# Reordering two passes over a 4096 x 4096 adjacency matrix: pair order, norm batches, first load places

## Chip, cores and metric

One NeuronCore of one Trainium2 chip. The metric is the device time of one execution in microseconds (us), the median of several runs.

## What is computed

A graph layer with attention, a layer norm, a second layer that weights each row's last 100 neighbours by powers of one half, and a second layer norm, for N = 4096 nodes and D = 64 features. `adj` holds zeros and ones (about two ones in a row).

```python
aggregated = x @ W_obj + b_obj + A.T @ (x @ W_nobj + b_nobj) + r @ W_rel + b_rel
scores = (x @ Wa_w[:d] + (r @ Wa_w[d:]).T + Wa_b) * A          # 4096 x 4096
attention = softmax(scores, axis=1)
x = layernorm(x + x @ W_skip + b_skip + einsum('ij,ik->ik', attention, aggregated))
rank = cumsum(adj != 0, axis=1); deg = rank[:, -1:]; k = minimum(deg, 100)
pos = rank - (deg - k)
w = mask * where(pos > 0, 0.5 ** (k - pos), 0)
out = layernorm(x + w @ (x @ weight) + bias)
```

## The kernel before

**Pass 1** (lines 777 to 812) reads `adj` in 32 units of 2 MB (4 tiles of 128 rows by 1024 columns), from the last rows and columns to the first. For each of the 128 tiles TensorE makes the score sums in a PSUM bank `zb` (L796), VectorE multiplies them by the tile and takes the row maximum in one instruction (L585), GpSimd negates the maximum (`neg_max`, L347), ScalarE takes the exponential with its row sum (L454), and TensorE adds the tile's share of A.T @ y into `acc` (24 matmuls, L806; y is held as three bf16 parts). SyncE issues a unit's load when the unit four before it has been read (L255 to L258), as `area_a` has four unit places. `combine` (L629) adds `acc` to the rows.

**Pass 2** (lines 866 to 887) reads `adj_t` in panels. A *pair* (k, m) is block k of 127 rows (32 blocks, and block 0 of 32 rows) by 1024 columns m (0 to 3): a load of 512 KB, for k = 0 of 128 KB. For a given m, block k needs the counts that block k+1 left: that is a *chain*, and there are four. A pair goes through these steps:

- `count` on TensorE (L824): 4 matmuls, two tiles, into one of three banks `vb`; they give the number of neighbours further on.
- ScalarE `Relu` (L495), one instruction a tile, which writes the bits of a bf16 power of two into a ring of 16 tiles.
- VectorE copies row 0 of both tiles (L712, `carried`) into row 0 of the panel of the chain's next pair. It waits for that panel's load to have landed.
- `products` on TensorE (L840): 6 matmuls into `acc`, issued `lag(j)` pairs after the count.

The panels lie in 31 places: 15 in `ahead`, 16 in `area_a`. SyncE issues load j once pair j-31 has been counted (L262 to L270). Loads, counts, Relus and copies all follow `PAIR_ORDER`, a list made at the top of the file. Before, it is a wave: chain m runs m blocks behind chain 0, so the list starts (32,0), (32,1), (31,0), (32,2), (31,1), (30,0) and ends (2,3), (1,2), (0,1), (1,3), (0,2), (0,3). In the middle three other pairs lie between a pair and its chain's next.

**Norm batches.** The rows of x for the products come in 8 batches of 512 rows. GpSimd makes y and its square (`begin_batch`, L358 to L362), VectorE the variance (`sum_batch`, L615, L616), GpSimd the power -1/2 (`invert_root`, L368), VectorE one Newton step (`polish_batch`, L621 to L623), GpSimd the normalised rows (L373) and their three bf16 parts (`split_x1`, L382 to L388). TensorE moves the parts to the block's rows (`shift`, L855), where it waits for `x1_parted`; VectorE saves them as `parts` (L656). Tables of tile numbers say at which tile of pass 2 a batch is summed (`SUMMED_AT`), polished and shifted.

**End.** When chain m is through, ScalarE saves its sums (`save_sums`, L476), TensorE multiplies them by the second weight (`multiply_sums`, L863), and the second norm follows on VectorE and GpSimd (`last_a` L666, `last_square` L418, `last_b` L615, `last_c` L679 to L684), strictly in the order of m; then the store.

Of the kernel before, what the change touches and what calls it, by code (L numbers as in the profile page):

```python
# [7 lines left out]
N, D, P = 4096, 64, 128  # L8
# [37 lines left out]
STEPS = NB + PAIRS - 1  # L46
PAIR_ORDER = [(NB - 1 - (s - m), m) for s in range(STEPS) for m in reversed(range(PAIRS)) if 0 <= s - m < NB]
# [8 lines left out]
def lag(j):  # L56

    return 6 if j < 17 else max(2, min(5, 5 - (j - 119) // 3))
# [37 lines left out]
LAST_UNITS = (GROUPS - 1) * UNITS * GT + GT  # L96

TAKE_AT = [next((j for j in range(len(PAIR_ORDER)) if used_by(j) > PAIR_AT[0, m]), len(PAIR_ORDER)) for m in range(PAIRS)]


def build(nc, xr_t_in, adj, adj_t, w_in, vecs_in, w_l1_in, out):
# [4 lines left out]
    with es:  # L106
# [54 lines left out]
        a_loaded = [sem(f"a_loaded{q}") for q in range(UNITS)]  # L161
        at_loaded = [sem(f"at_loaded{i}") for i in range(SLOTS)]
# [4 lines left out]
        z_ready, scored, max_ready, exped = sem("z_ready"), sem("scored"), sem("max_ready"), sem("exped")  # L167
# [3 lines left out]
        inv_ready, polished = sem("inv_ready"), sem("polished")  # L171
# [43 lines left out]

        def panel(j):
# [14 lines left out]
        def last_sums(m):  # L231

            return scores[:, m % 2, QB * D:2 * QB * D]
# [15 lines left out]
        def _(sp):  # L249
# [3 lines left out]
            for g in range(GROUPS):  # L253
                for u, q in enumerate(reversed(range(UNITS))):
                    if g:  # L255
                        sp.wait_ge(unit_read, (g - 1) * UNITS + u + 1)
                        sp.wait_ge(scored, ((g - 1) * UNITS + u + 1) * GT)
                    sp.dma_start(area_a[:, :, unit_cols(q)], adj_v[:, GROUPS - 1 - g, :, q * QC:(q + 1) * QC]).then_inc(a_loaded[q], 16)  # L258
# [18 lines left out]
        def _(pool):  # L277
# [71 lines left out]
            def begin_batch(m):  # L349
# [9 lines left out]
                yield  # L359
                link(nc.gpsimd.tensor_tensor(y, y, base[:, rows, :], ALU.add))  # L360
                yield
                nc.gpsimd.tensor_tensor(tmp_b[:, at, :], y, y, ALU.mult).then_inc(squared, 1)  # L362
                yield

            def invert_root(m):
                at = batch_at(m)
                pool.wait_ge(var_ready, m + 1)
                nc.gpsimd.tensor_tensor(ln_of(m)[:, 2, at], ln_of(m)[:, 1, at], power[:, at], ALU.pow).then_inc(inv_ready, 1)  # L368

            def normalise(m):  # L370
                at = batch_at(m)
                pool.wait_ge(polished, m + 1)
# [3 lines left out]
            def split_x1(m):  # L376
# [6 lines left out]
                yield  # L383
                link(nc.gpsimd.tensor_tensor(rest[:, :, :], x1[:, rows, :], hi, ALU.subtract))  # L384
                yield
                link(nc.gpsimd.tensor_copy(mid, rest[:, :, :]))  # L386
                yield
                nc.gpsimd.tensor_tensor(lo, rest[:, :, :], mid, ALU.subtract).then_inc(x1_parted, 1)  # L388
                yield

            work = chain(*(split_y(g) for g in range(2, GROUPS)), add_biases())
            first = begin_batch(0)
            for n in range(GROUPS * UNITS * GT):
                neg_max(n)
                next(work, None)
                if LAST_UNITS + 2 <= n < LAST_UNITS + 5:
                    next(first)
                if n == LAST_UNITS + 6:
                    invert_root(0)
                if n == LAST_UNITS + 8:  # L400
                    normalise(0)
                    split = split_x1(0)
                if n >= LAST_UNITS + 9:
                    next(split, None)
            for _ in split:
                pass
            for m in range(1, BATCHES):
                for _ in begin_batch(m):
                    pass
                invert_root(m)  # L410
                normalise(m)
                for _ in split_x1(m):
                    pass
# [20 lines left out]
        def _(act):  # L434
# [16 lines left out]
            def exps(g, q, t):  # L451
                n = (g * UNITS + UNITS - 1 - q) * GT + t
                act.wait_ge(max_ready, n + 1)
# [14 lines left out]
            share_exp(1)  # L468

            nc.scalar.activation(ln[:, 0, 4, :], power[:, :], ACT.Sqrt, scale=-1.0)  # L470

            def save_sums(m):
                act.wait_ge(w_used, PAIR_AT[0, m] + 1)
                if m >= 2:
                    act.wait_ge(sums_multiplied, m - 1)
# [12 lines left out]
            for n in range(TOTAL):  # L488
# [7 lines left out]
                for m in range(2):  # L496
                    if n == 2 * TAKE_AT[m] + 1:
# [430 lines left out]
```

## Time and profile before

| | us |
|---|---|
| median of 3 runs (380.1 to 381.92) | 380.94 |
| the profiled execution | 381.52 |
| its span, first to last instruction | 379.7 |
| busy in the span: PE, PEld, ACT, DVE, POOL | 335.5, 208.5, 321.1, 292.9, 129.2 |
| pass 1 up to the last exponential | about 190 |
| pass 2 from the first to the last Relu | about 191 to 364 |

PE is TensorE, PEld its weight loads, ACT ScalarE, DVE VectorE, POOL GpSimd, SP SyncE. `L712` is line 712 of the kernel. A wait is put down to what ended it. Matmuls are pipelined, so a busy PE is no PE at its peak. PEclk 1.00 is TensorE at 2.4 GHz, 0.50 at 1.2 GHz.

### The profile page before, as it was taken

To read this page: it belongs to the slowest core of one execution; us is meant where nothing else is said; L and a number is where in the kernel's file an instruction comes from. 1 tells how busy PE (TensorE), PEld (TensorE's weight loads), DVE (VectorE), ACT (ScalarE), POOL (GpSimd) and SP (SyncE) were. 2 spreads that over 40 slices of the span, in tenths; PEclk is the share of its full clock that TensorE was granted. 3 is DMA by queue.
4 is the path that set the end of the run, shared out by engine and by line. 5 is a ranking of instruction groups with operands and counts; after the bars stand their busy time and mean duration, and the time that the engine had idled before them with its cause. 6 is when DMAs were issued, how large, how long until landed. Compare 5 with 4: busy or idle time off the path is not lost.

```text
span 379.7 us, 12327 instructions
## 1 busy us (share of the span) xinstructions
PE 335.5 (88%) x4872; PEld 208.5 (55%) x4872; DVE 292.9 (77%) x556; ACT 321.1 (85%) x554; POOL 129.2 (34%) x275
## 2 busy tenths in 40 slices
PE   3989999998999997999678989898989989899970
PEld 3967877776777775777423444343434444344440
DVE  3788998998899897999766767676776767666365
ACT  1669998999899898899896989898999989899840
POOL 5715679111111111113536261607062433200042
PEclk9999999999999999999958999999999999999995
DMA  7998999999999999999999999999999999994013
GB/s 288 413 408 306 375 411 409 406 407 408 408 407 410 406 408 405 407 407 409 404 411 409 407 409 408 408 408 409 410 409 407 410 406 410 407 359 145 2 28 83
DMA packets 40744, 139.01 MB, mean 366 GB/s; under 512 B 6896, under 2 KB 7280, under 8 KB 40688
## 3 DMA queue, kind: packets, MB, share of 16 engines
q1 hardware_dynamic: 40400, 138.00, 92.5%
q8 instruction: 39, 0.64, 0.7%
q10 hardware_dynamic: 288, 0.23, 0.2%
q14 instruction: 17, 0.14, 0.1%
HBM read 137.17 MB, written 1.05 MB: 364 GB/s over the span
## 4 chain that ended last, share of the span: by engine, by line
PE 41%; issue 14%; DMA 13%; DVE 11%; ACT 11%; POOL 10%; SPq 0%; DVEq 0%; ACTq 0%; POOLq 0%
PE acc L806 14%; DMA area_a<-in_adj 12%; ACT area_z L495 9%; PE zb L796 9%; PE acc L840 6%; PE zb L824 6%; DVE scores L585 4%; PE zb L766 3%; POOL ln L368 3%; POOL rest L384 2%; DVE ahead L712 1%; POOL x_split L386 1%; PE zb L855 1%; POOL x_split L382 1%; DMA ahead<-in_xr_t 1%
## 5 line engine op out<-in xcount | busy, mean ns | idle before, releaser
L495 ACT ACTIVATE area_z<-zb,floor 128x512 uint16<-128x512 f32 x264 | 155.1, 732 | 16.7 <-PE zb L824 16.5
L454 ACT ACTIVATE scores<-scores,negmax 128x1024 f32<-128x1024 f32 x128 | 146.5, 1146 | 15.0 <-POOL negmax L347 14.3
L585 DVE CUSTOM_DVE_ANT_0 scores<-area_a,zb 128x1024 f32<-128x1024 f32 x128 | 149.1, 1217 | 11.6 <-PE zb L796 8.1
L806 PEld LDWEIGHTS acc<-parts,area_a 128*128 128x128 bf16 x3072 | 107.9, 98 | 38.1 <-issue 7.2
L806 PE MATMUL acc<-parts,area_a 128*128 128x64 bf16 x3072 | 112.9, 193 | 6.1 <-issue 5.6
L840 PE MATMUL acc<-area_z,parts 128*64 128x512 bf16 x792 | 107.1, 380 | 0.0
L796 PE MATMUL zb<-area_z 128*128 128x512 bf16 x256 | 76.6, 380 | 6.4 <-DMA area_a<-in_adj 3.6
L712 DVE COPY ahead<-area_z 1x1024 uint16<-1x1024 uint16 x64 | 50.1, 784 | 32.2 <-ACT area_z L495 32.1
L712 DVE COPY area_a<-area_z 1x1024 uint16<-1x1024 uint16 x64 | 49.4, 774 | 23.9 <-ACT area_z L495 23.6
L347 POOL TENSOR_SCALAR negmax<-top 128x1 f32<-128x1 f32 x128 | 26.8, 210 | 115.0 <-DVE top L585 114.9
L840 PEld LDWEIGHTS acc<-area_z,parts 128*64 128x64 bf16 x792 | 44.4, 109 | 33.2 <-issue 1.5
L824 PE MATMUL zb<-ahead,rank 128*64 128x512 bf16 (+1 forms) x272 | 46.5, 416 | 4.7 <-ACT area_z L495 3.5
L824 PE MATMUL zb<-area_a,rank 128*64 128x512 bf16 x256 | 41.1, 395 | 0.0
L368 POOL TENSOR_TENSOR ln<-ln,power 128x4 f32<-128x4 f32 x8 | 13.2, 1655 | 61.4 <-DVE ln L616 61.4
L824 PEld LDWEIGHTS zb<-ahead,rank 128*64 128x64 bf16 (+1 forms) x272 | 14.4, 110 | 31.2 <-ACT area_z L495 23.2
L824 PEld LDWEIGHTS zb<-area_a,rank 128*64 128x64 bf16 x256 | 13.6, 108 | 22.6 <-ACT area_z L495 15.4
L454 ACT ACTIVATION_READ_ACCUMULATOR scores<-scores,negmax 128x1 f32 x128 | 23.8, 186 | 0.0
L796 PEld LDWEIGHTS zb<-area_z 128*128 128x128 bf16 x256 | 16.1, 98 | 8.7 <-DMA area_a<-in_adj 6.2
L766 PE MATMUL zb<-w_all,ahead 128*128 128x194 f32 x64 | 13.4, 373 | 5.8 <-DMA ahead<-in_xr_t 5.8
L418 POOL TENSOR_TENSOR scores<-scores 128x512 f32<-128x512 f32 x3 | 3.1, 1039 | 39.6 <-DVE scores L666 39.6
L855 PE MATMUL zb<-x_split,band 128*128 128x192 bf16 x64 | 8.8, 261 | 8.8 <-POOL x_split L388 7.7
L766 PEld LDWEIGHTS zb<-w_all,ahead 128*128 128x128 f32 x64 | 12.5, 221 | 6.0 <-issue 5.7
(88 smaller groups left out, 192.4 us busy)
## 6 DMA issues: line engine op xcount, KB each, us to landing
area_a<-in_adj SPq DMA_DIRECT2D x32, 2048.0 KB, 14.4
ahead<-in_adj_t SPq DMA_DIRECT2D x64, 512.0 KB, 15.7
area_a<-in_adj_t SPq DMA_DIRECT2D x64, 512.0 KB, 15.9
ahead<-in_xr_t SPq DMA_DIRECT2D x4, 512.0 KB, 5.7
out<-rows_kept SPq DMA_DIRECT2D x4, 256.0 KB, 2.6
ahead<-in_adj_t SPq DMA_DIRECT2D x4, 128.0 KB, 15.7
vecs<-in_vecs ACTq DMA_DIRECT2D x1, 161.0 KB, 3.0
w_all<-in_w SPq DMA_DIRECT2D x1, 97.0 KB, 2.8
```

Of the source, the lines that this page charges most:

```text
L347: nc.gpsimd.tensor_scalar(negmax[:, g * GT + t, q:q + 1], top[:, n % SC:n % SC + 1], -1.0, None, ALU.mult).then_inc(max_ready, 1)
L368: nc.gpsimd.tensor_tensor(ln_of(m)[:, 2, at], ln_of(m)[:, 1, at], power[:, at], ALU.pow).then_inc(inv_ready, 1)
L454: nc.scalar.activation(scores[:, n % SC, :], scores[:, n % SC, :], ACT.Exp, bias=negmax[:, g * GT + t, q:q + 1], accum_out=sums[:, g * GT ...
L495: nc.scalar.activation(weights[:, n % RING, :], vb[n % 3], ACT.Relu, bias=floor[:, first:first + 1]).then_inc(w_made, 1)
L585: nc.vector.tensor_tensor_reduce(out=scores[:, n % SC, :], in0=area_a[:, t, unit_cols(q)], in1=zb[n % 2][:, :], scale=1.0, scalar=-3.0e38, ...
L712: nc.vector.tensor_copy(upper_bits(panel(after)[0:1, :]), weights[0:1, 2 * j % RING:2 * j % RING + 2, :].rearrange("p a i -> p (a i)")).th ...
L766: last = mm(proj_bank(p)[:, t % 2, :], xr_t[:, t * P:(t + 1) * P], w_all[:, :], start=n % 2 == 0, stop=True, skip_group_check=True)
L796: last = mm(zb[n % 2][:, h * ZC:(h + 1) * ZC], z_rows[:, row * P:(row + 1) * P], z_cols[:, unit_cols(q, h * ZC, ZC)], start=True, stop=True)
L806: last = mm(acc[q][:, b * D:(b + 1) * D], upper(area_a[:, t, unit_cols(q, b * P, P)]), parts[:, row + 1, k * D:(k + 1) * D], start=g == 0 ...
L824: last = mm(vb[n % 3][half, :], rank[0:at + rows, int(first), half], upper(panel(j)[0:at + rows, n % 2 * ZC:(n % 2 + 1) * ZC]), start=True ...
L840: last = mm(sums_of(m)[h * D:(h + 1) * D, :], parts[:, k, i * D:(i + 1) * D], weights_bf[:, (2 * j + h) % RING, :], start=k == NB - 1 and ...
L855: last = mm(half_bank[3][:, j * 3 * D:(j + 1) * 3 * D], band[:, at:at + P], x1_split[:, b % 2, BT - 1 - t, :], start=j == 0 and part == 0, ...
```

## The change

- `PAIR_ORDER` is block by block: (32,0) to (32,3), (31,0) to (31,3), and so on to (0,0) to (0,3). Three other pairs lie between a pair and its chain's next throughout, at both ends too.
- `lag` is 3 pairs, and 2 for the last four; it was 6, then 5 down to 2.
- In pass 1 the first two units go into free places of `ahead`, so that six unit loads are issued at the start; from the seventh on, a load again waits for the unit four before it.
- GpSimd negates 116 of the 128 maxima; the last 12 are negated on VectorE (`late_max`), each after the next tile's maximum. Batches 0 and 1 are begun before the end of pass 1, and both are summed there.
- The Newton step moves to GpSimd (four small instructions in `invert_root`); `polish_batch` is gone. Batches 2 to 7 are summed 36 tiles before they are needed, not 30.
- ScalarE loads the table for the square root (L470) 40 tiles before the end of pass 2, not at its start; the exponential of the last shares comes after 4 Relus.
- `save_sums` has four places and no longer waits for earlier sums. All four chains end together, so the saves and multiplies of all four stand at the very end.
- `shift` does each matmul as two halves of 64 rows of output.

```diff
-STEPS = NB + PAIRS - 1
-PAIR_ORDER = [(NB - 1 - (s - m), m) for s in range(STEPS) for m in reversed(range(PAIRS)) if 0 <= s - m < NB]
+PAIR_ORDER = [(k, m) for k in reversed(range(NB)) for m in range(PAIRS)]
...
-    return 6 if j < 17 else max(2, min(5, 5 - (j - 119) // 3))
+    return 3 if j < TOTAL // 2 - PAIRS else 2
...
-SUMMED_AT = [None, 0] + [NEEDED_AT[m] - 30 for m in range(2, BATCHES)]
-POLISHED_AT = [None, 4] + [NEEDED_AT[m] - 24 for m in range(2, BATCHES)]
+SUMMED_AT = [None, None] + [NEEDED_AT[m] - 36 for m in range(2, BATCHES)]
...
-SHIFTED_AT = [2, 16] + [NEEDED_AT[m] - 14 for m in range(2, BATCHES)]
+SHIFTED_AT = [0, 14] + [NEEDED_AT[m] - 14 for m in range(2, BATCHES)]
...
+LATE = (GROUPS - 1) * UNITS * GT + GT
...
-                    if g:
+                    if g > 1 or g and q < UNITS - 2:
                         sp.wait_ge(unit_read, (g - 1) * UNITS + u + 1)
...
             def invert_root(m):
...
-                nc.gpsimd.tensor_tensor(ln_of(m)[:, 2, at], ln_of(m)[:, 1, at], power[:, at], ALU.pow).then_inc(inv_ready, 1)
+                link(nc.gpsimd.tensor_tensor(inv, var, power[:, at], ALU.pow))
+                link(nc.gpsimd.tensor_tensor(half, var, inv, ALU.mult))
+                link(nc.gpsimd.tensor_tensor(half, half, inv, ALU.mult))
+                link(nc.gpsimd.tensor_scalar(half, half, -0.5, 1.5, ALU.mult, ALU.add))
+                link(nc.gpsimd.tensor_tensor(inv, inv, half, ALU.mult))
...
+            def late_max(n):
...
+                dve.wait_ge(scored, n + 1)
+                nc.vector.tensor_scalar(negmax[:, g * GT + t, q:q + 1], top[:, n % SC:n % SC + 1], -1.0, None, ALU.mult).then_inc(late_max_ready, 1)
...
-            while done < len(PAIR_ORDER):
-                products(done)
-                done += 1
-            multiply_sums(2)
-            multiply_sums(3)
+            products(done)
+            multiply_sums(0)
+            products(done + 1)
+            for m in range(1, PAIRS):
+                multiply_sums(m)
```

How the order of instructions moves, at three places. First ScalarE where pass 1 ends (exponentials into `scores`) and pass 2 begins (Relus into `area_z`); L460 and L463 are the exponential of the shares. Before, and then with the change:

```order
L454 ACTIVATE scores,sums<-scores,negmax 128x1024 x24
L460 ACTIVATE share<-share 128x32
L470 ACT_TABLE_LOAD
L470 ACTIVATE ln<-power 128x8
L495 ACTIVATE area_z<-zb,floor 128x512 x258
```

```order
L457 ACTIVATE scores,sums<-scores,negmax 128x1024 x24
L493 ACTIVATE area_z<-zb,floor 128x512 x4
L463 ACTIVATE share<-share 128x32
L493 ACTIVATE area_z<-zb,floor 128x512 x221
L500 ACT_TABLE_LOAD
L500 ACTIVATE ln<-power 128x8
L493 ACTIVATE area_z<-zb,floor 128x512 x38
L474 ACTIVATE scores<-acc 128x512
L493 ACTIVATE area_z<-zb,floor 128x512
```

The table load and the root now stand behind 225 Relus, and the first save of sums (L474) before the last Relu.

Second GpSimd in pass 2, one norm batch from the square to the last bf16 part, before and with the change:

```order
L362 TENSOR_TENSOR tmp_b<-tmp_a 128x256
L368 TENSOR_TENSOR ln<-ln,power 128x4
L373 TENSOR_TENSOR rows_kept<-tmp_a,ln 128x4x64
L382 CAST x_split<-rows_kept 128x4x64
L384 TENSOR_TENSOR rest<-rows_kept,x_split 128x256
L386 CAST x_split<-rest 128x4x64
L388 TENSOR_TENSOR x_split<-rest,x_split 128x4x64
```

```order
L371 TENSOR_TENSOR tmp_b<-tmp_a 128x256
L378 TENSOR_TENSOR ln<-ln,power 128x4
L379 TENSOR_TENSOR ln<-ln 128x4
L380 TENSOR_TENSOR ln<-ln 128x4
L381 TENSOR_SCALAR ln<-ln 128x4
L382 TENSOR_TENSOR ln<-ln 128x4
L386 TENSOR_TENSOR rows_kept<-tmp_a,ln 128x4x64
L395 CAST x_split<-rows_kept 128x4x64
L396 TENSOR_TENSOR rest<-rows_kept,x_split 128x256
L397 CAST x_split<-rest 128x4x64
L398 TENSOR_TENSOR x_split<-rest,x_split 128x4x64
```

Four instructions of 4 elements a partition stand where GpSimd waited for VectorE.

Third SyncE's last loads (a 32x1024 load is a pair of block 0), before and with the change:

```order
L270 DMA area_a<-in_adj_t 128x1024 x16
L270 DMA ahead<-in_adj_t 128x1024
L270 DMA ahead<-in_adj_t 32x1024
L270 DMA ahead<-in_adj_t 128x1024 x2
L270 DMA ahead<-in_adj_t 32x1024
L270 DMA ahead<-in_adj_t 128x1024
L270 DMA ahead<-in_adj_t 32x1024 x2
```

```order
L281 DMA ahead<-in_adj_t 128x1024 x15
L281 DMA area_a<-in_adj_t 128x1024 x16
L281 DMA ahead<-in_adj_t 128x1024 x4
L281 DMA ahead<-in_adj_t 32x1024 x4
L284 DMA out<-rows_kept 128x8x64 x4
```

The four small loads, which were spread over the last seven, now come last together.

## Rows read from the trace of the kernel before

**Rows 1.** The page, sections 2 (40 slices of 9.5 us) and 3 (queues).

```profile
GB/s 288 413 408 306 375 411 409 406 407 408 408 407 410 406 408 405 407 407 409 404 411 409 407 409 408 408 408 409 410 409 407 410 406 410 407 359 145 2 28 83
q1 hardware_dynamic: 40400, 138.00, 92.5%
```

**Rows 2.** Windows: each engine's busy time, then PEclk, DMA share, GB/s.

```profile
201.20:336.00 134.80, 126.00 (x1108) 57.46 (x1106) 93.52 (x160) 121.85 (x209) 50.97 (x57) 1.00 1.03 408
348.00:350.00 2.00, 2.00 (x22) 1.00 (x18) 1.21 (x2) 2.00 (x4) 0.00 (x0) 1.00 0.08 31
...
28.00:34.00 6.00, 5.23 (x126) 4.23 (x125) 5.03 (x11) 5.12 (x10) 2.96 (x9) 1.00 0.77 266
34.00:46.00 12.00, 12.00 (x277) 9.40 (x274) 12.00 (x21) 12.00 (x23) 7.45 (x22) 1.00 0.99 372
...
188.50:191.90 3.40, 0.00 (x0) 0.00 (x0) 0.00 (x0) 3.37 (x8) 2.44 (x4) 0.87 1.02 408
191.00:201.20 10.20, 9.03 (x37) 2.90 (x39) 8.00 (x16) 8.53 (x16) 4.33 (x5) 0.50 1.02 407
```

**Rows 3.** Who waited for whom, whole span: us in total, times, longest.

```profile
ACT area_z L495 <- PE zb L824: 16.5, 20, 1.6
PEld zb L855 <- POOL x_split L388: 10.6, 6, 1.8
```

**Rows 4.** Groups by line, whole span: busy us, mean ns, idle before.

```profile
L495 ACT ACTIVATE area_z<-zb,floor 128x512 uint16<-128x512 f32 x264 | 155.1, 732 | 16.7 <-PE zb L824 16.5
L712 DVE COPY area_a<-area_z 1x1024 uint16<-1x1024 uint16 x64 | 49.4, 774 | 23.9 <-ACT area_z L495 23.6
L347 POOL TENSOR_SCALAR negmax<-top 128x1 f32<-128x1 f32 x128 | 26.8, 210 | 115.0 <-DVE top L585 114.9
```

**Rows 5.** Timeline of one norm batch in pass 2 (DVE, POOL, PE).

```profile
254.84 0.39 DVE L615 TENSOR_REDUCE ln<-tmp_b 128x4 f32<-128x256 f32 x1
...
255.51 1.77 POOL L368 TENSOR_TENSOR ln<-ln,power 128x4 f32<-128x4 f32 x1 [9.45 <-DVE ln L616]
259.67 0.61 POOL L373 TENSOR_TENSOR rows_kept<-tmp_a,ln 128x256 f32<-128x256 f32 x1 [2.39 <-DVE ln L623]
260.35 0.79 POOL L382 CAST x_split<-rows_kept 128x256 bf16<-128x256 f32 x1
...
264.07 0.51 PE L855 MATMUL zb<-x_split,band 128*128 128x192 bf16 x4 [1.28 <-POOL x_split L388]
```

**Rows 6.** Timeline where pass 1 ends and pass 2 begins.

```profile
186.11 0.40 POOL L382 CAST x_split<-rows_kept 128x256 bf16<-128x256 f32 x1
...
189.84 1.28 ACT L470 ACT_TABLE_LOAD   x1
...
191.25 2.40 ACT L495 ACTIVATE area_z<-zb,floor 128x512 uint16<-128x512 f32 x4
```

**Rows 7.** Timeline of SyncE's queue: issue of the fifth and the seventh unit load.

```profile
29.58 0.37 SPq L258 DMA_DIRECT2D area_a<-in_adj  x1
...
39.46 0.37 SPq L258 DMA_DIRECT2D area_a<-in_adj  x1
```

**Rows 8.** Timeline of the end of pass 2 and of the second norm.

```profile
360.52 0.64 PE L824 MATMUL zb<-ahead,rank 33*64 33x512 bf16 x4
360.63 0.69 DVE L666 TENSOR_TENSOR scores<-acc,rows_kept 128x512 f32<-128x512 f32 x1
360.98 1.26 ACT L495 ACTIVATE area_z<-zb,floor 128x512 uint16<-128x512 f32 x2 [1.04 <-PE zb L824]
...
362.13 0.60 ACT L476 ACTIVATE scores<-acc 128x512 f32<-128x512 f32 x1
...
363.19 1.16 PE L863 MATMUL acc<-w_l,scores 128*128 128x128 f32 x8
...
364.39 0.69 DVE L666 TENSOR_TENSOR scores<-acc,rows_kept 128x512 f32<-128x512 f32 x1 [1.02 <-PE acc L863]
...
375.98 0.69 DVE L684 TENSOR_TENSOR rows_kept<-scores,ln 128x512 f32<-128x512 f32 x1
```

More of the change, by code:

```diff
@@ L93 @@
 FILLS = [0] + [sum(len(fills(b)) for b in range(m + 1)) for m in range(BATCHES)]
-LAST_UNITS = (GROUPS - 1) * UNITS * GT + GT
-TAKE_AT = [next((j for j in range(len(PAIR_ORDER)) if used_by(j) > PAIR_AT[0, m]), len(PAIR_ORDER)) for m in range(PAIRS)]
+LATE = (GROUPS - 1) * UNITS * GT + GT
+FIRST_TILES = GROUPS * UNITS * GT
 def build(nc, xr_t_in, adj, adj_t, w_in, vecs_in, w_l1_in, out):
@@ L161, in build @@
         a_loaded = [sem(f"a_loaded{q}") for q in range(UNITS)]
+        ahead_loaded = [sem(f"ahead_loaded{u}") for u in range(2)]
         at_loaded = [sem(f"at_loaded{i}") for i in range(SLOTS)]
@@ L214, in z_bank, with unit_area, unit_loaded @@
             return acc[(2 * c + i) % BANKS][:, :].bitcast(bf16)[0:6, :]
+        def unit_area(g, q):
+            if g == 0 and q >= UNITS - 2:
+                at = 6 + GT * (UNITS - 1 - q)
+                return ahead[:, at:at + GT, :]
+            return area_a[:, :, unit_cols(q)]
+        def unit_loaded(g, q):
+            if q >= UNITS - 2:
+                return (a_loaded[q], g * 16) if g else (ahead_loaded[UNITS - 1 - q], 16)
+            return a_loaded[q], g * 16 + 16
         def panel(j):
@@ L495, in _ @@
                 nc.scalar.activation(weights[:, n % RING, :], vb[n % 3], ACT.Relu, bias=floor[:, first:first + 1]).then_inc(w_made, 1)
-                for m in range(2):
-                    if n == 2 * TAKE_AT[m] + 1:
-                        save_sums(m)
+                if n == 3:
+                    share_exp(1)
+                if n == TOTAL - 2:
+                    save_sums(0)
+                if n == TOTAL - 40:
+                    nc.scalar.activation(ln[:, 0, 4, :], power[:, :], ACT.Sqrt, scale=-1.0)
+            save_sums(1)
             save_sums(2)
@@ L696, in _ @@
             unit(g + 1, 3)
-            waiting = iter([None] * LAST_UNITS)
-            work = chain([None], combines([3]), islice(waiting, 3), sum_batch(0), waiting)
-            unit(g + 1, 2, extra=work)
-            unit(g + 1, 1, extra=work)
-            unit(g + 1, 0, extra=chain(combines([2]), polish_batch(0)), pace=3)
-            dve.wait_ge(max_ready, GROUPS * UNITS * GT)
-            for _ in paced(share_a(1)):
+            unit(g + 1, 2, extra=chain([None], combines([3])))
+            unit(g + 1, 1, extra=chain(sum_batch(0), sum_batch(1)))
+            unit(g + 1, 0)
+            late_max(FIRST_TILES - 1)
+            for _ in chain(paced(share_a(1)), combines([2, 1, 0])):
                 pass
-            jobs = [combines([1, 0])]
+            jobs = []
             for j, (k, m) in enumerate(PAIR_ORDER):
@@ L713, in _ @@
                 for b in range(BATCHES):
[L714 removed]
+                    if b >= 2 and j == SUMMED_AT[b] // 2:
                         jobs.append(sum_batch(b))
[L716 to L717 removed]
                     for i in range(len(fills(b))):
@@ L805, in unit @@
                         for k in range(3):
-                            last = mm(acc[q][:, b * D:(b + 1) * D], upper(area_a[:, t, unit_cols(q, b * P, P)]), parts[:, row + 1, k * D:(k + 1) * D],
+                            last = mm(acc[q][:, b * D:(b + 1) * D], upper(unit_area(g, q)[:, t, b * P:(b + 1) * P]), parts[:, row + 1, k * D:(k + 1) * D],
                                       start=g == 0 and b == 0 and t == 0 and k == 0, stop=True, skip_group_check=True)
@@ L854, in shift @@
                         at = P + down - part * P
-                        last = mm(half_bank[3][:, j * 3 * D:(j + 1) * 3 * D], band[:, at:at + P], x1_split[:, b % 2, BT - 1 - t, :],
-                                  start=j == 0 and part == 0, stop=True, skip_group_check=True)
+                        for half in (0, P // 2):
+                            last = mm(half_bank[3][half:half + P // 2, j * 3 * D:(j + 1) * 3 * D], band[:, at + half:at + half + P // 2],
+                                      x1_split[:, b % 2, BT - 1 - t, :], start=j == 0 and part == 0, stop=True, skip_group_check=True)
                 last.then_inc(shifted, 1)
```

81 lines of the change are left out of this document (30 added, 51 removed).

## Prediction

> **What bounds the kernel now.** I read the page's slices first. From slice 6 to slice 35 the loads run at 404 to 411 GB/s, in both passes alike [rows 1], and the windows say the same: 408 GB/s with every DMA engine busy from 201 to 336 us [rows 2]. So the loads are at a rate that doesn't depend on who uses them, and the 138 MB set a floor. They end at about 350.0 us: 31 GB/s are left in the last 2 us before it [rows 2]. Yet pair 130's count, a pair that had landed by then, starts at 360.52 [rows 8]. Pass 2 is some 11 us behind its loads at the end. The reader should see two clocks: loads, done at 350, and the work on them, which ends 11 us later and has a serial second norm of 16 us behind it.
>
> Why is the work late? ScalarE's Relus are busy 155.1 us for 264, so 0.587 us each and 1.17 a pair, but idle 16.7 us, nearly all behind the counts [rows 4]. The counts wait behind the shift: TensorE stands 10.6 us in six waits for GpSimd's parts of x [rows 3], one a batch for batches 2 to 7. The batch shown tells how: variance from 254.84, power, then 2.39 us in which GpSimd waits for VectorE's Newton step, then the parts, and the shift starts at 264.07, having waited 1.28 us (1.8 for its weights) [rows 3, 5]. That is 9.2 us where 9.2 - 1.8 = 7.4 were free.
>
> **The norm chain.** Summing 6 tiles (3 pairs) earlier frees 3 x 1.17 = 3.5 us: 10.9 in all. The chain loses the 2.39 us and gets four GpSimd instructions of 4 elements. No row has these; the nearest is the negated maximum, 210 ns [rows 4], with 0.07 between GpSimd's instructions (260.28 to 260.35 [rows 5]): 4 x 0.28 = 1.1 us. If each also has to wait for one of VectorE's copies (774 ns [rows 4]) it is 4.0. I take 1.1, since the 210 ns were measured beside a busy VectorE. The chain is then 7.9 us (at most 10.8) of 10.9, and the six waits go. The three Newton instructions leave VectorE, which counts nothing, as its copies wait for ScalarE [rows 4].
>
> The cast L382 takes 0.40 us with no copy beside it [rows 6] and 0.79 among the copies [rows 5]. The Trainium skill (SBUF — State Buffer, Summary: rules for kernel authors) speaks against moving small work to GpSimd here: beside certain VectorE instructions, the second of the two to start is blocked until the first is finished. By that rule the chain is the 10.8 above, and the sum is still the same; the 0.40 and 0.79 agree with it in direction.
>
> **Between the passes.** The table load and root (189.84 to 191.25 [rows 6]) leave the start, so the first Relu follows the last exponential at about 189.8. Twelve negations go to VectorE, some 0.2 us each if they are like GpSimd's 210 ns [rows 4]: nothing if its pauses for loads cover them, 2.5 if none does. I take 0.5, as only the last unit's four have no load behind them to wait for, and the loads' gain below gives that back. Late in pass 2 the table load and root cost 1.5, where ScalarE has time to spare. The exponential of the shares keeps its length and its engine; it counts nothing.
>
> **The pair order.** With three pairs between a chain's steps from the start, the wave's stalls at both ends go (they are the rest of the 16.7 us idle). Work alone, from 189.8: 155.1 + 3.5 + 1.5 + 0.6 (one save) = 160.7, so the last Relu would end at 350.5 us. The 3.5 are the 17 shifts: 0.51 us on TensorE each [rows 5], of which I count 0.2, the rest lying beside a Relu; in halves they are twice as many matmuls of half the columns of weights, two side by side as the counts are, so I leave them at that. A `lag` of 3 issues the same products earlier; the ring of 8 pairs covers it.
>
> **The six first places.** In 28 to 46 us the loads lose (408 - 266)/408 x 6 + (408 - 372)/408 x 12 = 2.1 + 1.1 = 3.2 us [rows 2], because the fifth unit is issued only at 29.58 [rows 7]. With the change the gap is met two units later: four units keep the engines busy to about 29.5 (the rate falls behind 28 us [rows 2]), six units 2 x 5.1 us longer (2 MB at 408 GB/s), to about 39.7, and the seventh is still issued when the third has been read, at 39.46 [rows 7], with the same latency behind it. So the gap is moved more than closed. I take 0.5 us gained, between 0 and 3.2.
>
> **The new end.** The loads set it. Last byte 350.0 - 0.5 = 349.5; four small loads of 0.32 come last, so (1,3) lands at 348.2. Then, in turn:
> - the copy of the carried row, which waits for that load: 0.8 [rows 4], 349.0;
> - count to second Relu, 360.52 to 362.24: 1.7 [rows 8], 350.7;
> - seven Relus to the one before the last: 7 x 0.587 = 4.1, 354.8;
> - the first save 0.6, and its multiply up to VectorE's add (363.19 to 364.39): 1.2 [rows 8], 356.7 with 0.05 between;
> - the second norm in order, first add to last product: 360.63 to 376.67 = 16.0, less the 1.0 for which the second add waited for a multiply (now done earlier) [rows 8]: 371.7;
> - store and end, 376.67 to 379.7: 3.0, 374.7.
>
> The norm of all four chains now lies behind the last pair; before, its first add ran at 360.63 while Relus still came [rows 8]. That gives back part of the gain. The profiled execution would be 374.7 + 1.8 = 376.5 against 381.5; it lies 0.6 above the median, so I forecast **375.9** against 380.94 (1.3% faster). A measurement can tell 0.5%, about 1.9 us. The work alone is ready 5.5 us before the loads let it (last Relu 350.5 against 354.8 + 1.2 = 356.0): stalls up to that cost nothing.
>
> **Rivals.**
> - A, the work does not catch up with the loads. TensorE is idle for 3.40 us between the passes, and from 191.0 to 201.2 the granted clock is 0.50, 1.2 GHz [rows 2]. With `lag` 3 the products fall into such a stretch, where before there were mostly counts. Price: between 1.7 us (what ScalarE idles in it now, 10.20 - 8.53) and 5.1 (half of it). One such stretch fits into the 5.5; with other stalls the end is 0.5 to 5 us later: 376 to 381, say 378.5.
> - B, slower than before: the half clock comes back in pass 2. Once the loads are the bound, TensorE pauses for each panel, which it does not do now; for it speak those 3.40 us, against it that in pass 1 the clock stayed at 1.00 through the load gap of 28 to 46 us [rows 2]. It decides from the third stretch of 10.2 us: 3 x 5.1 - 5.5 = 9.8 later, 385.7.
> - C, the load gap is closed: 3.2 instead of 0.5 gained, 373.2. For it speaks that 372 GB/s from 34 to 46 may be part of the same gap.
> - D, the norm chain is still waited for (Newton held up behind copies, over 10.9 us): six waits of 1.8 come back, 10.7 - 5.5 = 5.2 later, 381.1. The change then doesn't do what it says.
> - E, 408 GB/s is what the work asked for and no ceiling: then the end is the work's, 5.5 earlier, 370.4. Against it: full DMA engines and one rate in both passes. The Trainium skill (DMA: Bandwidth & Descriptors, Specifications) gives 435 GB/s for the fabric, by which the 138 MB take 317 us, an estimate, and E holds; its other figure, about 358 from HBM, would need 385 us, more than the span, and the measured 408 decides against that one.
>
> **Chances.** Forecast 0.60 (its own range 374 to 378), A 0.15, B 0.06, C 0.10, D 0.05, E 0.04. Range 372.5 to 380.0: it takes in C and most of A, and leaves out B, D and E. Faster by over 0.5% (below 379.0): forecast, C, E and some two fifths of A, 0.80; slower (above 382.8): B and a little of D, 0.07; between: 0.13.
>
> **What would show it.** Right: TensorE no longer waits for `x_split`; ScalarE's idle time in front of Relus moves to the last third of pass 2, and counts or VectorE's copies there wait for panels; the loads end at 349 to 350; about 20 us lie between the first save of sums and the end of the span. Wrong: loads still 8 us or more ahead of their counts at the end (A, B or D, told apart by PEclk and by waits on `x_split`), a DMA rate over 415 GB/s (E), or loads that end before 348 (C).

## The result, and the profile after

The changed kernel takes 378.07 us (median of 9 runs, 375.46 to 380.13) against 380.69 for the kernel before beside it: ratio 0.9924, 95% interval 0.9902 to 0.9946. That is 0.8% faster, 2.2 us above the forecast of 375.9 and inside the range. The profiled execution is the slowest of the nine, 380.13, with a span of 378.4; the forecast for it was 376.5 and 374.7. Of all the runs below one (light loads, 380.10 us) is slow, over 1.5% above the fastest of its kernel, and is left out of the table and of every comparison.

First the page's slices of 9.5 us, which answer to [rows 1].

```profile
GB/s 283 416 407 408 334 374 370 397 406 408 407 407 409 406 406 408 406 406 408 405 408 408 410 409 408 407 407 409 409 407 411 408 407 409 408 398 185 3 29 83
```

From the ninth slice to the 35th the rate is the same 405 to 411. The dip of [rows 1] (306, 375) is now 334, 374, 370, 397: later, longer and no smaller.

Next the waits over the whole span (us in total, times, longest), against [rows 3].

```profile
DVE area_a L719 <- DMA area_a<-in_adj_t: 17.1, 33, 1.2
DVE ahead L719 <- DMA ahead<-in_adj_t: 14.7, 25, 2.4
ACT area_z L493 <- PE zb L829: 8.9, 19, 1.8
```

TensorE's 10.6 us behind `x_split` are gone from the list. In their place VectorE's copy of the carried row waits 58 times for its panel: pass 2 now meets its loads, for the first time at 251.61 us. ScalarE's wait for counts fell from 16.5 to 8.9 us.

One norm batch on the timeline, against [rows 5].

```profile
248.49 0.39 DVE L628 TENSOR_REDUCE ln<-tmp_b 128x4 f32<-128x256 f32 x1
...
249.16 1.95 POOL L378 TENSOR_TENSOR ln<-ln,power 128x4 f32<-128x4 f32 x1 [7.15 <-DVE ln L629]
251.19 0.20 POOL L379 TENSOR_TENSOR ln<-ln 128x4 f32<-128x4 f32 x1
...
251.76 0.62 POOL L381 TENSOR_SCALAR ln<-ln 128x4 f32<-128x4 f32 x1
252.47 0.20 POOL L382 TENSOR_TENSOR ln<-ln 128x4 f32<-128x4 f32 x1
...
256.51 0.67 POOL L398 TENSOR_TENSOR x_split<-rest,x_split 128x256 bf16<-128x256 f32 x1
...
259.84 0.50 PE L861 MATMUL zb<-x_split,band 128*64 128x192 bf16 x8
```

From the variance at 248.49 to the last part at 257.18 it takes 8.7 us, and the shift starts 2.7 us later without a wait.

Between the passes, ScalarE's timeline at its first Relu, against [rows 6], and two windows (busy time of PE, PEld, DVE, ACT, POOL, then PEclk, DMA share, GB/s), against [rows 2].

```profile
190.35 1.82 ACT L493 ACTIVATE area_z<-zb,floor 128x512 uint16<-128x512 f32 x3
```

The windows:

```profile
188.50:191.90 3.40, 1.31 (x14) 0.50 (x10) 2.25 (x5) 3.40 (x7) 3.03 (x7) 1.00 1.03 410
193.00:196.40 3.40, 3.20 (x16) 1.34 (x16) 2.48 (x4) 2.51 (x5) 0.95 (x1) 0.50 1.03 410
```

The first Relu starts at 190.35 in place of 191.25. TensorE, which did nothing in the window from 188.5 to 191.9, is now busy for 1.31 us of it, and the half clock (1.2 GHz) that followed lasts 3.4 us in place of 10.2. In the second profile of the changed kernel (the first experiment below) it lasts 6.8 us; here are six of them:

```profile
191.00:197.00 6.00, 5.94 (x26) 2.20 (x26) 3.43 (x5) 5.08 (x10) 2.44 (x3) 0.50 1.02 408
```

Last, the end. The windows in which the loads run out:

```profile
336.00:340.00 4.00, 3.99 (x34) 2.01 (x34) 2.54 (x5) 4.00 (x7) 0.00 (x0) 1.00 1.04 406
340.00:344.00 4.00, 3.46 (x28) 1.63 (x24) 2.19 (x3) 3.56 (x7) 0.00 (x0) 1.00 0.83 258
344.00:348.00 4.00, 3.83 (x30) 1.92 (x30) 1.95 (x3) 3.69 (x7) 0.00 (x0) 1.00 0.63 195
348.00:350.00 2.00, 1.29 (x10) 0.67 (x10) 0.25 (x1) 1.50 (x3) 0.00 (x0) 1.00 0.28 51
350.00:352.00 2.00, 0.49 (x6) 0.43 (x8) 1.36 (x3) 0.15 (x2) 0.00 (x0) 1.00 0.04 14
```

The chain that ended last (start, us, what):

```profile
331.49 19.05 DMA ahead<-in_adj_t
...
350.64 0.74 DVE ahead L719
...
351.51 0.64 PE zb L829 x4
...
353.36 1.42 PE acc L845 x12
354.78 0.57 PE zb L829 x4
...
359.44 1.10 PE acc L869 x8
360.56 0.70 DVE scores L675
...
374.73 0.69 DVE rows_kept L693
```

Read it from the top: the load of panel (1,3), issued at 331.49, lands at 350.55; the copy into it follows at 350.64, the counts and Relus of the last five pairs follow that, the first add of the second norm comes at 360.56 and its last product at 374.73. No wait of the norm batches is in this chain. The bound has changed from work to loads, as forecast; the way from the landing to the end is longer than forecast.

### The profile page after: what moved, and what is told of

Its sections match the earlier page's. It is cut to its first block, busy times and chain, and to the rows that moved or that the text cites. A ratio compares the mean times of both kernels' runs of the same rounds, so it can differ in the third digit from the quotient of the medians.

```text
span 378.4 us, 12455 instructions
## 1 busy us (share of the span) xinstructions
PE 335.1 (89%) x4936; PEld 219.7 (58%) x4936; DVE 292.5 (77%) x544; ACT 323.5 (85%) x554; POOL 139.0 (37%) x295
## 4 chain that ended last, share of the span: by engine, by line
PE 60%; DMA 23%; DVE 7%; issue 5%; ACT 4%; POOL 0%; SPq 0%; DVEq 0%; ACTq 0%
PE acc L811 20%; PE acc L845 13%; PE zb L801 12%; PE zb L829 10%; DMA ahead<-in_adj_t 9%; DMA area_a<-in_adj_t 8%; DMA area_a<-in_adj 4%; PE zb L771 4%; ACT area_z L493 2%; ACT scores L457 2%; DVE scores L595 2%; DMA ahead<-in_xr_t 1%; PE zb L861 1%; DVE ln L628 1%; PE acc L758 1%
## 5 line engine op out<-in xcount | busy, mean ns | idle before, releaser
L493 ACT ACTIVATE area_z<-zb,floor 128x512 uint16<-128x512 f32 x264 | 157.7, 715 | 9.7 <-PE zb L829 8.9
L457 ACT ACTIVATE scores<-scores,negmax 128x1024 f32<-128x1024 f32 x128 | 146.4, 1145 | 14.9 <-POOL negmax L358 11.3
L595 DVE CUSTOM_DVE_ANT_0 scores<-area_a,zb 128x1024 f32<-128x1024 f32 x120 | 139.9, 1216 | 10.3 <-PE zb L801 6.2
L811 PEld LDWEIGHTS acc<-parts,area_a 128*128 128x128 bf16 x2880 | 101.3, 98 | 39.2 <-issue 11.1
L811 PE MATMUL acc<-parts,area_a 128*128 128x64 bf16 x2880 | 106.6, 194 | 9.7 <-issue 9.6
L845 PE MATMUL acc<-area_z,parts 128*64 128x512 bf16 x792 | 109.5, 381 | 0.0
L845 PEld LDWEIGHTS acc<-area_z,parts 128*64 128x64 bf16 x792 | 49.1, 109 | 29.4 <-issue 2.0
L358 POOL TENSOR_SCALAR negmax<-top 128x1 f32<-128x1 f32 x116 | 24.3, 210 | 107.0 <-DVE top L595 107.0
L829 PEld LDWEIGHTS zb<-ahead,rank 128*64 128x64 bf16 (+1 forms) x272 | 16.1, 108 | 30.3 <-ACT area_z L493 20.2
L829 PEld LDWEIGHTS zb<-area_a,rank 128*64 128x64 bf16 x256 | 15.3, 107 | 26.1 <-ACT area_z L493 19.4
L446 ACT ACTIVATE rows_kept<-zb 128x256 f32<-128x256 f32 x16 | 5.9, 382 | 5.9 <-DVE cs L570 5.8
```

The costliest lines, as they stand in the source:

```text
L358: nc.gpsimd.tensor_scalar(negmax[:, g * GT + t, q:q + 1], top[:, n % SC:n % SC + 1], -1.0, None, ALU.mult).then_inc(max_ready, 1)
L446: nc.scalar.activation(rows_kept[:, two_tiles(p), :], proj_bank(p)[:, :, D:3 * D], ACT.Copy).then_inc(kept_saved, 1)
L457: nc.scalar.activation(scores[:, n % SC, :], scores[:, n % SC, :], ACT.Exp, bias=negmax[:, g * GT + t, q:q + 1], accum_out=sums[:, g * GT ...
L493: nc.scalar.activation(weights[:, n % RING, :], vb[n % 3], ACT.Relu, bias=floor[:, first:first + 1]).then_inc(w_made, 1)
L595: nc.vector.tensor_tensor_reduce(out=scores[:, n % SC, :], in0=unit_area(g, q)[:, t, :], in1=zb[n % 2][:, :], scale=1.0, scalar=-3.0e38, o ...
L811: last = mm(acc[q][:, b * D:(b + 1) * D], upper(unit_area(g, q)[:, t, b * P:(b + 1) * P]), parts[:, row + 1, k * D:(k + 1) * D], start=g = ...
```

## The experiments

Ratios are to the kernel before in the same session. 0.1% is 0.38 us.

| kernel | median us | ratio | 95% interval |
|---|---|---|---|
| changed kernel, again | 379.06 | 0.9942 | 0.9914 to 0.9970 |
| four first places | 379.10 | 0.9945 | 0.9920 to 0.9970 |
| light loads | 375.61 | 0.9856 | 0.9819 to 0.9892 |
| ring of six | 376.22 | 0.9871 | 0.9843 to 0.9899 |
| lag 3 to the end | 377.14 | 0.9915 | 0.9887 to 0.9943 |
| before + norm part | 375.53 | 0.9864 | 0.9831 to 0.9897 |
| norm part undone | 379.65 | 0.9980 | 0.9958 to 1.0002 |
| ring, staggered end | 375.10 | 0.9855 | 0.9825 to 0.9885 |
| the same, copies sorted | 373.48 | 0.9783 | 0.9756 to 0.9811 |
| ring, old order | 372.79 | 0.9775 | 0.9745 to 0.9805 |
| before + norm + ring | 373.16 | 0.9805 | 0.9787 to 0.9824 |
| old order in the change | 376.10 | 0.9880 | 0.9861 to 0.9900 |

**The changed kernel again**, with no edit.

> The changed kernel once more, as the measure for the other three on the same chip. Theory (loads bound the end): the last adj_t load lands between 346 and 352 us, the count of pair 127 follows its load by the copy and no more, and the spans of the runs scatter over 1% because they follow that landing. Rival (ScalarE and TensorE bound the end): the spans scatter no more than those of the kernel before, about 0.6%.

It scattered from 375.75 to 380.8 (1.3%), and the kernel before from 379.6 to 382.74 (0.8%). Here is VectorE's timeline at the copy into panel (1,3), the first of the last five copies, in the first profile of the change:

```profile
350.64 3.36 DVE L719 COPY ahead<-area_z 1x1024 uint16<-1x1024 uint16 x5 [2.39 <-DMA ahead<-in_adj_t]
```

And in this one:

```profile
349.00 3.36 DVE L719 COPY ahead<-area_z 1x1024 uint16<-1x1024 uint16 x5 [2.27 <-DMA ahead<-in_adj_t]
```

The spans are 378.4 and 376.8: from this copy to the end both take 27.8 us, so the 1.6 us between these two runs are the loads'. That bears the theory out for two executions.

**Four first places.**

```diff
-                    if g > 1 or g and q < UNITS - 2:
+                    if g:
-            if g == 0 and q >= UNITS - 2:
...
             return area_a[:, :, unit_cols(q)]
```

> The first two blocks of adj go to area_a again, so only four are on their way when the first is read; everything else is as in the changed kernel. Theory (six first places only move the gap in the loads from the fifth unit to the seventh): within 0.7 us of the changed kernel, block 31 landed within 0.7 us of 181.2. Rival (the gap is closed by them): about 3 us slower than the changed kernel.

379.10 against 379.06, with intervals of about 1 us to either side: the six first places are worth nothing that can be measured. Its slices show the gap in slices 4 and 5, as in [rows 1]:

```profile
GB/s 284 415 407 310 395 410 407 409 406 409 408 405 410 404 406 406 410 406 407 404 410 410 407 411 406 407 408 411 406 407 408 410 407 409 408 382 165 5 29 83
```

Against 408 GB/s, these two slices of 9.5 us lose 2.6 us ((98 + 13) / 408 x 9.5). In the changed kernel the four slices 334 to 397 lose 3.7 by the same sum: moved by two units, and not smaller.

**Light loads.**

```diff
+                if j >= 2 * SLOTS:
+                    n = min(n, 32)
```

> From pair 62 on each adj_t load brings 32 rows of 128, so the rest of the panel holds an earlier block: that part of the input is left out, while counts, Relus and products are all done. Theory (the loads bound the last third of pass 2): the work alone remains, its last Relu but one near 350 and the end 19.8 us later, 369 to 371 us, and the runs scatter less. Rival (the work bounds the end): within 1 us of the changed kernel. A third (half of each): 373 to 375.

By the ratio it gained 3.3 us on the changed kernel of the same session: nearest to the third outcome, neither theory nor rival. ScalarE's timeline tells why:

```profile
349.56 3.36 ACT L495 ACTIVATE area_z<-zb,floor 128x512 uint16<-128x512 f32 x5 [0.59 <-PE zb L831]
...
353.29 0.69 ACT L495 ACTIVATE area_z<-zb,floor 128x512 uint16<-128x512 f32 x1
```

The last Relu ends at 353.98, where the changed kernel ended it at 359.59 (358.90 and 0.69). The span is 372.8, 4.0 and 5.6 us under those of the two profiles of the change. Yet this is not the work alone, since the loads of the first 62 pairs are whole. VectorE waits five times for a panel between 256.8 and 266.6 us, 6.8 us in all, and ScalarE stands 2.8 us behind that (0.46, 1.13 and 1.24). The last of these waits, on VectorE and on ScalarE:

```profile
266.62 0.72 DVE L721 COPY area_a<-area_z 1x1024 uint16<-1x1024 uint16 x1 [1.78 <-DMA area_a<-in_adj_t]
267.94 2.42 ACT L495 ACTIVATE area_z<-zb,floor 128x512 uint16<-128x512 f32 x4 [1.24 <-PE zb L831]
```

From there on its Relus follow one another almost without a gap, but for the table load, so the 2.8 us are not won back. Without them the last Relu would end at 351.2, an estimate, near the 350.5 that I had worked out, and the work is ahead of the loads by 6.8 to 8.4 us (2.8 more than the 4.0 and 5.6). The five times that are compared lie between 372.98 and 376.53, which says little on whether the loads' end makes the scatter.

**The ring of six.** Units 0 to 19 of `adj` go round through six places, the rest through four.

```diff
+PLACE = [(4, 5, 0, 1, 2, 3)[u % 6] if u < 20 else u % UNITS for u in range(GROUPS * UNITS)]
...
-                        sp.wait_ge(unit_read, (g - 1) * UNITS + u + 1)
+                        sp.wait_ge(unit_read, same[-1] + 1)
```

> The two first places in ahead stay in turn for the first 20 of the 32 blocks of adj, so a ring of six places in place of six first places alone. Theory (the loads lose some 3.5 us between 38 and 46 us, and the loads set the end): the seventh block is issued at about 30 us in place of 39.6, no 2 us bin between 28 and 60 falls below 380 GB/s, block 31 lands near 178 in place of 181.2, the loads end 3 us earlier and the time falls by 2.5 to 3.5 us. Rival 1 (the lost rate has another cause than a late issue): the slices 4 to 7 stay at 330 to 400 GB/s and the time stays. Rival 2 (pass 1 is bound by its work): the loads of pass 1 are earlier but block 31 and the end are not.

2.7 us by the ratios. SyncE's timeline with the ring has the issue of the seventh unit at 29.84:

```profile
29.84 5.03 SPq L273 DMA_DIRECT2D ahead<-in_adj  x2
```

In the changed kernel, with [rows 7] in mind, it is:

```profile
39.58 11.55 SPq L269 DMA_DIRECT2D area_a<-in_adj  x3
```

The slices of the ring have no gap left but a small one at the change to four places (382):

```profile
GB/s 279 414 407 407 405 408 406 409 404 408 407 408 405 403 382 405 408 409 406 406 409 408 412 406 409 406 410 408 409 406 410 408 407 407 409 408 169 0 30 84
```

This is the theory's outcome: a late issue was the cause of the lost rate, and loads that end earlier shorten the time. Yet its copy into (1,3) starts at 346.31, 2.7 to 4.3 us earlier than in the two profiles of the change, and its span is only 1.1 to 2.7 shorter. The rest agrees with the clock: after TensorE's pause for that panel (1.81 us busy of 3.0) it was granted half of it for 3.4 us.

```profile
346.00:349.00 3.00, 1.81 (x16) 0.83 (x16) 2.66 (x5) 1.36 (x3) 0.00 (x0) 1.00 0.01 5
349.00:352.40 3.40, 3.40 (x18) 1.01 (x16) 0.67 (x1) 1.22 (x3) 0.00 (x0) 0.51 0.00 0
```

This is rival B in small: 29.4 us from the copy to the end in place of 27.8.

**Lag 3 to the end.**

```diff
-    return 3 if j < TOTAL // 2 - PAIRS else 2
+    return 3
```

> The changed kernel with a lag of 3 up to the last pair, so that the count of pair 129 no longer stands behind two products. In the changed kernel and in the one with light loads the last three pairs take 1.99 + 1.34 + 1.82 us and 1.86 + 1.34 + 1.82 us where 1.16 is the step of the Relus. Theory (the end after the last carried row is TensorE's order there): 1.0 to 1.5 us faster than the changed kernel. Rival (the second norm waits for VectorE anyway): no change.

1.0 us by the ratios to the changed kernel of the other session, 0.3 to the first measurement, with overlapping intervals: not settled by the times. The trace shows the mechanism: after each of the last counts come six products, not twelve, and the next count follows after 1.33 us.

```profile
350.05 0.64 PE L829 MATMUL zb<-ahead,rank 33*64 33x512 bf16 x4
350.61 0.84 PE L845 MATMUL acc<-area_z,parts 128*64 128x512 bf16 x6
351.38 0.64 PE L829 MATMUL zb<-ahead,rank 33*64 33x512 bf16 x4
```

From the copy into (1,3), at 347.94, to the end of the span at 375.2 it is 27.3 us, so 0.5 of the 1.0 to 1.5 expected arrived in these two executions.

**The norm part alone, on the kernel before.** `SUMMED_AT` at -36, and `invert_root` as in the change; `polish_batch` gone.

> The kernel before with the norm part of the change alone: sums 6 tiles earlier, Newton step on GpSimd; the chains stay a block apart, the first two batches and the first places stay. Theory (the six waits were the work's delay, and the loads bound the rest; the second norms still overlap the last pairs): 4 to 7 us faster than before, 374 to 377, so the whole gain of the change or more, and the new pair order is worth nothing or costs up to 2 us. Rival (the new order was needed, since the waits of the order a block apart at both ends remain): 0 to 2 us faster than before, 379 to 381.

5.1 us faster than before, and 2.3 to 3.0 faster than the whole change by the ratios, as the theory had it. The norm part is all of the gain and more; something else in the change costs. This kernel too meets its loads: its copies wait 30 times for a panel, 16.6 us in all, so 5.1 us is not all that the six waits were worth to the work.

**The norm part undone in the change**, for batches 2 to 7.

```diff
-SUMMED_AT = [None, None] + [NEEDED_AT[m] - 36 for m in range(2, BATCHES)]
+SUMMED_AT = [None, None] + [NEEDED_AT[m] - 30 for m in range(2, BATCHES)]
+POLISHED_AT = [None, None] + [NEEDED_AT[m] - 24 for m in range(2, BATCHES)]
...
+                    nc.gpsimd.tensor_tensor(inv, var, power[:, at], ALU.pow).then_inc(inv_ready, 1)
```

> The changed kernel with the norm part undone for batches 2 to 7: sums 30 tiles ahead, Newton step on VectorE. Theory (TensorE waits six times for the parts of x, 1.3 to 1.8 us each, of which some 4 us hide behind the loads): 3.5 to 6.5 us slower than the changed kernel, 381 to 384. Rival (the waits would hide behind the loads): within 1 us of it.

Only 1.4 to 2.1 us slower by the ratios: a miss of the theory's size. The waits are back in full, and the copies' waits for panels are nearly gone with them:

```profile
PEld zb L874 <- POOL x_split L405: 10.6, 6, 1.8
...
DVE ahead L730 <- DMA ahead<-in_adj_t: 2.6, 4, 0.8
```

What the waits cost the work is read on ScalarE: each of the six leaves it idle for 1.45 us, 8.7 in all (1.56 in the kernel before), where TensorE's weights wait 1.76. One of the six here, one in the kernel before, and the changed kernel, where 124 Relus follow one another over the same stretch:

```profile
225.06 18.69 ACT L500 ACTIVATE area_z<-zb,floor 128x512 uint16<-128x512 f32 x32 [1.45 <-PE zb L842]
...
244.49 5.89 ACT L495 ACTIVATE area_z<-zb,floor 128x512 uint16<-128x512 f32 x10 [1.56 <-PE zb L824]
...
202.29 72.49 ACT L493 ACTIVATE area_z<-zb,floor 128x512 uint16<-128x512 f32 x124 [1.04 <-PE zb L829]
```

By the light loads 6.8 to 8.4 of the 8.7 us lie behind the loads, which leaves 0.3 to 1.9, and 1.4 to 2.1 were measured: the two agree.

**A staggered end**, on the ring: chains 0 to 2 run ahead in the last 12 pairs. The lag stays 3 to the end, and the first saves and multiplies come earlier.

```diff
+LAST_PAIRS = [(2, 0), (2, 1), (2, 2), (1, 0), (2, 3), (1, 1), (0, 0), (1, 2), (0, 1), (1, 3), (0, 2), (0, 3)]
```

> The ring of six places, a lag of 3 to the end, and the last 12 pairs in another order: chain 0 and then 1 and 2 run ahead so that (0, 0) stands 5 pairs before the end, and the saves and multiplies of chains 0 and 1 come among the last pairs. Theory (loads set the end, then TensorE's order, then the serial norms): ring 3, lag 1.2, norms begun 2 to 3 us earlier, so 5 to 7 us faster than the changed kernel, 371 to 373. Rival (the work, which is 4 to 5 us ahead of the loads, is the bound once the ring is there): no better than the ring alone less 1.2, so 375.

0.6 us better than the ring alone, with overlapping intervals: the rival's time, but not its reason. On TensorE's timeline a count waits 2.77 us for VectorE's copy:

```profile
343.96 0.65 PE L835 MATMUL zb<-area_a,rank 128*64 128x512 bf16 x4 [2.77 <-DVE area_a L725]
```

A window right behind it shows the half clock (PEclk, third from the end, 0.50):

```profile
346.00:348.00 2.00, 2.00 (x13) 1.02 (x11) 1.39 (x2) 1.26 (x2) 0.00 (x0) 0.50 0.15 43
```

That copy stood in VectorE's queue behind one whose panel landed later. The next kernel sorts the copies by panel.

```diff
+COPIES = sorted((PAIR_AT[k - 1, m], j) for j, (k, m) in enumerate(PAIR_ORDER) if k)
```

> The staggered end once more, with VectorE's copies in the order of the panels they go into (in the first try the copy for the panel of (1, 0) stood behind the one for (2, 3), whose load landed 1.9 us later, and the count of (1, 0) waited 2.8 us for it), chain 0's multiply behind the last count, and the second save behind the last Relu. Theory (that order was what ate the gain): no count waits over 1.5 us for a copy, the clock stays at 1.00 to the last product, 3 to 4 us faster than the first try, 371 to 372. Rival (TensorE's pauses for panels bring the half clock back whatever the order): the clock falls again between 340 and 356 us and the time stays at 374 to 375.

2.7 us faster than the first try where 3 to 4 were expected, no count waits over 0.3 us for a copy, and in the windows the clock stays at 1.00:

```profile
344.00:348.00 4.00, 4.00 (x34) 1.58 (x32) 2.55 (x4) 3.79 (x8) 0.00 (x0) 1.00 0.26 86
348.00:352.00 4.00, 3.98 (x34) 1.51 (x34) 1.47 (x2) 4.00 (x9) 0.00 (x0) 1.00 0.00 0
```

Three edits went in together here; what of the 2.7 us is the sorting was not tried alone.

**The old order of pairs**, in the change with the ring, and in the change as it is. The old lags and the early saves and multiplies go back with it.

```diff
-PAIR_ORDER = [(k, m) for k in reversed(range(NB)) for m in range(PAIRS)]
+PAIR_ORDER = [(NB - 1 - (s - m), m) for s in range(STEPS) for m in reversed(range(PAIRS)) if 0 <= s - m < NB]
```

> The changed kernel with the ring of six places and the old order of pairs, a block apart, with its lags and its early saves and multiplies; the first two norm batches, the Newton steps and the table load stay as in the change. Theory (the norm part and the start of the change are gains, its order of pairs costs some 4 us at the end since all four second norms come behind the last pair): 27.9 us from the landing of the last 128-row panel to the end become 24, and with the ring's 3 us the time is 371 to 373. Rival (the order a block apart starves ScalarE at both ends by more than the 4 us that the work is ahead): 375 or more.

> The changed kernel with the old order of pairs, a block apart, and its lags, early saves and multiplies, and without the ring: the order of the change undone alone. Theory (the new order puts all four second norms behind the last pair, 27.9 us from the landing of the last 128-row panel to the end in place of 24): 3 to 4 us faster than the changed kernel, 374.5 to 376. Rival (the two orders are worth the same, and the ring with the old order owes its time to something else): within 1 us of the changed kernel, 378 to 379.

With the ring 3.7 us faster than the ring with the new order, as the theory had it; without it 1.7 to 2.4 faster than the change, between the theory's 3 to 4 and the rival's 1. VectorE's timeline in the second: the copy into (1,3), the first add, the last product.

```profile
349.68 0.73 DVE L723 COPY ahead<-area_z 1x1024 uint16<-1x1024 uint16 x1 [1.42 <-ACT area_z L497]
...
354.52 0.69 DVE L679 TENSOR_TENSOR scores<-acc,rows_kept 128x512 f32<-128x512 f32 x1
...
369.88 0.69 DVE L697 TENSOR_TENSOR rows_kept<-scores,ln 128x512 f32<-128x512 f32 x1
```

4.8 us from the copy to the first add, where the change takes 9.9 (350.64 to 360.56); the norm itself is 16.1 in place of 14.9, since it waits between chains. Together that is 20.9 against 24.8, 3.9 us less. But the two copies are not alike: with the old order this one waits for ScalarE and not for its panel, and the chain that ended last leaves the loads at an earlier panel.

```profile
324.57 16.45 DMA area_a<-in_adj_t
```

It lands at 341.02, and from there to the end at 373.6 the chain is work. So the old order takes the very last loads off the critical path. The price of the new order is what the times say, 1.7 to 3.7 us.

**Norm part and ring on the kernel before**, nothing else.

> The kernel before with the norm part alone and the ring of six places: neither the first two norm batches moved ahead, nor the table load, nor the new order. It differs from the ring with the old order by the start of pass 2, where the norm part alone reached pair 30 at 230.8 us and the ring with the old order at 226.1. Theory (the loads are the bound, and work that is 4 us later still meets them): 372.5 to 374, within 1.2 us of the ring with the old order. Rival (with the loads 3 us earlier the late start of the work decides): 375 to 377.

The theory's time, 1.1 us slower by the ratios than the ring with the old order, with overlapping intervals. The rest of the change (batches moved ahead, later table load, last maxima on VectorE, shifts in halves) is worth at most about that. Without the ring they are worth nothing measurable (0.9880 against 0.9864).

## Why the prediction was right, and where its terms were off

The direction, the mechanism and the new bound came as forecast; the gain is about half of it. In the profiled execution the span is 3.7 us over the sum, and two terms make it: the landing of (1,3) came 2.35 us late, and the way from there to the first save took 1.3 more. In the second profile of the change it is 2.1 us (376.8 against 374.7), 0.7 and the same 1.3. Point by point:

- **Norm chain: right in kind.** Forecast 7.9 us of 10.9, at most 10.8; measured 8.7. The Newton instructions take 1.1 us in the mean of a batch and the gaps 0.07 each, 1.4 in place of 1.1; rival D did not come. The 0.21 of the negated maximum was measured in pass 1, with no copy of a carried row beside it; beside one, an instruction takes about 0.6 (last section). What the waits were worth was mis-sized: 10.7 us in rival D, where ScalarE shows 8.7 (1.45 each), since I took the wait of TensorE's weights (1.8) for that of the Relus.
- **Between the passes: right.** First Relu 190.35 against 189.8; late maxima 0.15 us each against 0.2. Rival A speaks of a half clock there: it got shorter. But the earlier start brought nothing measurable: old order in the change, 0.9880, against the norm part alone, 0.9864.
- **Work alone: about right.** 350.5 forecast for the last Relu, about 351.2 by the light loads, an estimate. The margin to the loads is 6.8 to 8.4 us where 5.5 was forecast, as the last Relu behind the loads came 2.0 to 3.6 us later than the 356.0 of the sum. The copies wait for panels from 251.61 on, and not only in the last third of pass 2.
- **Six first places: right to be small.** The gap moved; 0.5 forecast, 0 measured, and the ring shows that 2.2 to 4.0 us were there to be had (2.2 on the norm part alone, 2.7 on the change, 4.0 on the old order in the change). Rival C was the right idea for a change not made.
- **Loads' end: 2.4 us too early.** (1,3) forecast for 348.2; it landed at 350.55, and in the second profile of the change just before 349.00. I took a rate that ends at once. In the windows from 340 the share of the DMA engines falls from 1.04 to 0.83, 0.63, 0.28 and 0.04 while the last panels are waited for.
- **Seven Relus at 0.587: 1.1 too short.** From the second Relu of (1,3), which ends at about 353.2, to the first save at 358.42 it is 5.2 us in place of 4.1. The step of the sum was ScalarE's, but the chain shows TensorE's counts and products there, and with the switch from a lag of 3 to 2 twelve products stand before a count (353.36, 1.42 us). Undoing the switch gave 0.5 back in the trace.
- **The new end: right in length.** From the first save to the end of the span I forecast 19.9 us; it starts at 358.42, so it is 20.0. First add to last product is 14.9 of the 15.0. What was missed is the comparison: I wrote that the order gives back part of the gain and never priced it against the old order. That price is 1.7 to 3.7 us in the times, and it is where the rest of the norm part's 5.1 us went.

Why the runs of the change scatter over 5 us stays open. Two profiles follow the landing of (1,3), but no trace shows why it lands 1.6 us apart. The load gap of pass 1 is not the whole reason: with the new order the ring, which has hardly any gap left, still scatters over 3.3 us, and with the old order six runs scatter over 1.9 with the gap and six with the ring over 1.9 too. So the scatter goes with the new order, whose end hangs on the last panel, more than with the gap; the sets are of 4 to 12 runs, and this was not tested by itself.

The best version measured is the change with the ring and the old order, 372.79 us, 2.25% faster than before (0.9775, 0.9745 to 0.9805). The sorted staggered end and the norm part with the ring lie within its interval.

## What to carry to other kernels

When a change lifts one bound, price the work that now lies behind the next one against how the old order had hidden it: here the norm part gave 5.1 us, and the order that put all four second norms behind the last load took a third or more of that back. More places at the start of a pass only move the gap in its loads, as long as the reader stays equally late; a ring that keeps the places until the reader has caught up closes it. In a queue served in order, sort what waits for loads by when the loads land; that this alone gave the 2.7 us of the staggered end was not shown.

## What the hardware showed that I had not expected

- The last loads do not end together. From 340 us on about 1.94 MB were left (258 x 4, 195 x 4, 51 x 2 and 14 x 2 GB/s x us), 4.8 us at 408 GB/s, and they took until about 351: the engines' share fell step by step. Whether a different cut of the last panels would even it out was not tried.
- In each of the six norm batches of pass 2 one of GpSimd's four Newton instructions takes 0.55 to 0.62 us and the other three 0.19 or 0.20; in the two batches of pass 1 all four take 0.19 or 0.20. The long one is the one that starts while VectorE's copy of a carried row is running, and it ends when that copy ends: L381 above runs from 251.76 to 252.38, the copy from 251.61 to 252.34. Five times it is the TENSOR_SCALAR, once the TENSOR_TENSOR behind it (L382). The Trainium skill (SBUF — State Buffer, Summary: rules for kernel authors) says that beside certain VectorE instructions the second one to issue is blocked until the first finishes; this trace agrees. The chain of 10.8 us, which has all four wait for a copy, did not come, since only one in four met one.

```profile
251.61 0.73 DVE L719 COPY area_a<-area_z 1x1024 uint16<-1x1024 uint16 x1 [0.54 <-DMA area_a<-in_adj_t]
...
L381 POOL TENSOR_SCALAR ln<-ln x8: 193/588/625, 182.2 to 313.7; 128x4 f32<-128x4 f32 x8
```

(The last line is a summary of L381: shortest, median and longest in ns.)

- The half clock can come back late in pass 2 after a pause of TensorE of 1 to 3 us for a panel (the ring, the staggered end); with the ring the way from the copy to the end was 1.6 us longer. In the change itself a pause of the same kind (0.49 us busy from 350 to 352) left the clock at 1.00 up to 360.
